# A narrower wait before the first projection, and the last token tile in two halves

### What is the reference?

```python
# x: (4, 512, 512) float32
x = x + 0.5 * ffn(layernorm(x), w_gate_up, w_proj)
x = x + attention(layernorm(x), w_qkv, w_proj, b_proj)   # linear attention, relu on q and k, 16 heads of 32
x = x + 0.5 * ffn(layernorm(x), w_gate_up, w_proj)

def ffn(x, w_gate_up, w_proj):        # weights rounded to -s, 0, s per group of 64 (s = mean |w|)
    gate, up = split(x @ ternary(w_gate_up).T)           # 2 x 2048 columns
    return rms_norm(silu(gate) * up) @ ternary(w_proj).T # 2048 -> 512
```

### Which lines change?

The first two projections wait for the use of pair 29, the last one in the `proj_ps` banks, where they waited for all 32. In the stretch of tiles 4 to 7, VectorE's `ffn_out` of the tile four before stands between the second and the third quarter of the low halves, where it stood behind all four quarters and `x_low`. The last tile's projection is made as two halves of 256 output columns, each of 32 matmuls into a bank of its own (64 matmuls in all where there were 32), and each half has its own addition on VectorE and its own store.

```diff
+LAST_THIRD = max(j for j in range(4 * EARLY) if j % 3 == 2)
...
+        def last_half(s):
+            return (proj_ps[:, FFN_USE[FFN_TILES - 1] % 2, 0:256], gate_ps[:, 0, 0:256])[s]
...
-            for i in range(FFN_TILES - 3, FFN_TILES):
+            for i in range(FFN_TILES - 3, FFN_TILES - 1):
                 store(i)
-            sp.wait_ge(out_stored, 16 * LAYER)
+            for s in range(2):
+                cols = slice(256 * s, 256 * s + 256)
+                sp.wait_ge(proj_used, FFN_USE[FFN_TILES - 1] + 1 + s + CREDIT)
+                sp.dma_start(out_v[BLOCKS - 1, TILES - 1][:, cols], x_tile(BLOCKS - 1, TILES - 1)[:, cols])\
+                  .then_inc(out_stored, 16)
+            sp.wait_ge(out_stored, 16 * (LAYER + 1))
...
+            def ffn_out_last():
+                use, tile = FFN_USE[FFN_TILES - 1], x_tile(BLOCKS - 1, TILES - 1)
+                for s in range(2):
+                    cols = slice(256 * s, 256 * s + 256)
+                    dve.wait_ge(proj_done, use + 1 + s)
+                    nc.vector.scalar_tensor_tensor(out=tile[:, cols], in0=last_half(s), scalar=FFN_OUT,
+                                                   in1=tile[:, cols], op0=ALU.mult, op1=ALU.add).then_inc(proj_used, 1)
...
                     h_low(i, q)
                     if i < 7 and q == 1:
                         ln_apply(2, i - 3)
+                    if i >= 4 and q == 1:
+                        ffn_out(i - 4)
                 if i < 7:
                     x_low(2, i - 3)
-                if i >= 4:
-                    ffn_out(i - 4)
...
-            ffn_out(FFN_TILES - 1)
+            ffn_out_last()
...
                 if i < 2:
-                    pe.wait_ge(up_used, 4 * EARLY + CREDIT)
+                    pe.wait_ge(up_used, LAST_THIRD + 1 + CREDIT)
...
+            def project_last():
+                use = FFN_USE[FFN_TILES - 1]
+                pe.wait_ge(proj_used, use + 1)
+                for s in range(2):
+                    for r in range(2):
+                        pe.wait_ge(hT_here[r], 16 * FFN_TILES)
+                        for j in range(HC):
+                            mm = nc.tensor.matmul(last_half(s),
+                                                  h_turned(FFN_TILES - 1)[:, r, j, :],
+                                                  down_w[:, j, 256 * s:256 * s + 256],
+                                                  start=(r + j == 0), stop=(r == 1 and j == HC - 1))
+                    mm.then_inc(proj_done, 1)
...
-            project(FFN_TILES - 1)
+            project_last()
```

### What does the profiler show before the change?

One profiled execution on the slowest core, in us unless ns is written; L12 is line 12 of the kernel. 1 busy time (PEld: TensorE's weight loads), 2 busy tenths in 40 slices (PEclk: granted clock), 3 DMA queues, 4 the chain that ended last, 5 costly groups with the idle time before them and its releaser, 6 DMA issues.

```text
span 889.1 us, 12467 instructions
## 1 busy us (share of the span) xinstructions
PE 874.6 (98%) x4704; PEld 415.5 (47%) x4704; DVE 472.0 (53%) x950; ACT 374.9 (42%) x736; POOL 72.7 (8%) x107
## 2 busy tenths in 40 slices
PE   6899999999999999999999999999999999999998
PEld 5544444444444444455555555444444444444443
DVE  7899997824245445535464737453333444433232
ACT  6877667545334445212121213253334443433331
POOL 3210001200000000100000000000000010000000
PEclk7999999999999999999999999999999999999999
DMA  9999609996435687523322304054433343332235
GB/s 281 137 171 134 84 0 164 198 201 136 96 75 132 113 167 157 92 49 48 47 50 27 70 15 81 13 93 68 95 76 72 72 72 72 71 72 60 60 68 133
DMA packets 251387, 84.96 MB, mean 96 GB/s; under 512 B 237888, under 2 KB 240448, under 8 KB 251328
## 3 DMA queue, kind: packets, MB, share of 16 engines
q1 hardware_dynamic: 242704, 70.54, 42.8%
q0 software_dynamic: 3872, 4.72, 3.8%
q10 hardware_dynamic: 4752, 8.91, 3.0%
HBM read 25.43 MB, written 4.19 MB: 33 GB/s over the span
## 4 chain that ended last, share of the span: by engine, by line
PE 94%; DMA 2%; DVE 1%; SPq 1%; ACT 1%; issue 1%; ACTq 0%; DVEq 0%
PE proj_ps L1141 25%; PE gate_ps L1127 22%; PE up_ps L1127 22%; PE gate_ps L1237 7%; PE up_ps L1237 7%; PE proj_ps L1151 5%; PE proj_ps L1127 3%; DMA att_w<-aw_hl 1%; SPq L395 1%; PE gate_ps L1166 1%; PE up_ps L1166 1%; PE sum_ps L1113 1%; PE proj_ps L1252 1%; DMA xs<-in_L_attn_x_dram 1%; DMA xs<-xn 0%
## 5 line engine op out<-in xcount | busy, mean ns | idle before, releaser
L1141 PE MATMUL proj_ps<-down_w,slots 128*128 128x512 bf16 x960 | 211.3, 379 | 0.0
L1127 PE MATMUL gate_ps<-gu_w,xT 128*128 128x512 bf16 (+1 forms) x904 | 203.6, 368 | 1.3 <-DMA xT<-xn 1.3
L1127 PE MATMUL up_ps<-gu_w,xT 128*128 128x512 bf16 (+1 forms) x904 | 203.3, 368 | 0.0
L835 DVE SCALAR_TENSOR_TENSOR slots<-up_ps,silu 128x512 f32<-128x512 f32 x118 | 81.5, 691 | 176.1 <-PE up_ps L1127 154.2
L1141 PEld LDWEIGHTS proj_ps<-down_w,slots 128*128 128x128 f16 x960 | 94.0, 98 | 113.0 <-DVE xs L857 0.2
L587 ACT ACTIVATE silu<-gate_ps 128x512 f32<-128x512 f32 x118 | 69.6, 590 | 166.9 <-PE gate_ps L1127 166.6
L1127 PEld LDWEIGHTS gate_ps<-gu_w,xT 128*128 128x128 f16 x904 | 86.7, 98 | 101.4 <-DMA xT<-xn 1.7
L1127 PEld LDWEIGHTS up_ps<-gu_w,xT 128*128 128x128 f16 x904 | 86.1, 98 | 99.1
L597 ACT ACTIVATE o_buf<-slots 128x512 f32<-128x512 f32 x128 | 80.6, 630 | 99.9 <-DVE slots L835 99.3
L857 DVE SCALAR_TENSOR_TENSOR xs<-proj_ps,xs 128x512 f32<-128x512 f32 x32 | 22.1, 691 | 136.7 <-PE proj_ps L1141 136.7
L848 DVE SCALAR_TENSOR_TENSOR slots<-slots,inv 128x512 f16<-128x512 f32 x124 | 91.0, 744 | 2.8 <-ACT slots L608 2.8
(11 more groups left out here) (105 smaller groups left out, 733.0 us busy)
## 6 DMA issues: line engine op xcount, KB each, us to landing
out_dram<-xs SPq DMA_DIRECT2D x16, 256.0 KB, 2.3
slots<-in_L_ffn_w_gate_up_dram ACTq DMA_DIRECT2D x6, 512.0 KB, 7.5
aw_raw<-in_L_attn_w_qkv_dram ACTq DMA_DIRECT2D x12, 256.0 KB, 2.7
aw_raw<-in_L_attn_w_qkv_dram SPq DMA_DIRECT2D x12, 256.0 KB, 3.0
xs<-in_L_attn_x_dram SPq DMA_DIRECT2D x2, 1024.0 KB, 8.1
slots<-slots SPq DMA_TRANSPOSE x76, 4.4
xs<-in_L_attn_x_dram ACTq DMA_DIRECT2D x1, 1024.0 KB, 12.0
aw_raw<-in_L_ffn_w_gate_up_dram POOLq DMA_DIRECT2D x4, 256.0 KB, 8.3
```

The lines of the kernel that those rows point to most:

```text
L835: nc.vector.scalar_tensor_tensor(out=h_rows(i, q), in0=bank(up_ps, j), scalar=gu_out(i), in1=silu_rows(j), op0=ALU.mult, op1=ALU.mult).the ...
L1127: mm = nc.tensor.matmul(bank(ps, j)[:, first:first + width], xT(m)[:, t, r, k, :], gu_w[:, k, c:c + width], start=(k + r == 0), stop=(k == ...
L1141: mm = nc.tensor.matmul(proj_ps[:, use % 2, :], h_turned(i)[:, r, j, :], down_w[:, j, :], start=(r + j == 0), stop=(r == 1 and j == HC - 1))
```

### How fast was the old version?

| What | Value |
|---|---|
| Median of three executions | 892.62 us (890.82 to 892.72) |
| Profiled execution, its time and its span | 890.9 us, 889.1 us |
| TensorE matmuls busy | 874.6 us (98%) |
| VectorE busy | 472.0 us (53%) |
| ScalarE busy | 374.9 us (42%) |
| Chain that ended last | PE 94%, DMA 2%, DVE 1%, SP queue 1%, ACT 1%, issue 1% |
| TensorE's granted clock, mean | 0.994 |
| Stores of one tile, 256 KB, issue to landing | 2.3 us (median) |

### What happened to the run time?

About level: a run takes 0.30% less time than it did.

The changed kernel takes 889.34 us (median of 8 executions, 888.24 to 891.33), beside 892.31 us for the kernel before (median of 8, 890.82 to 893.52). The ratio is 0.9970, with a 95% interval of 0.9959 to 0.9981, so the time fell by 0.2 to 0.4%. The bound of 0.2% between faster and same, a ratio of 0.998, lies just inside this interval, and the result counts as same. The profiled execution took 889.62 us. Its span is 887.82 us, where the kernel before had 889.07 us; these are the same spans as 887.8 and 889.1 us, to a hundredth.

What follows compares the result with a forecast made beforehand. The prediction took TensorE to bound the kernel at both places. It summed 0.97 us of wait, 0.3 of addition and 0.2 of store to about 1.5 us off 892.62, so 891.1 us, range 889.3 to 892.4.

Steps and rivals of the forecast that it cites:

- The wait at the first projection: Between the last early pair and the first projection: the 0.97 us wait of TensorE goes, counted whole.
- The moved addition: At the third projection: ffn_out, about 2.5 us earlier on VectorE, keeps a TensorE 0.97 us earlier from waiting for the bank.
- Narrow matmuls: Last projection: 64 matmuls of 256 columns take the same 6.9 us as 32 of 512; slower case 6.9 us more, chance 0.04.
- The tail: Behind the last matmul: half addition saves some 0.3 us, half store perhaps 0.2; the first half's lie under the second's matmuls.
- The sum: Whole kernel: 0.97 + 0.3 + 0.2, about 1.5 us of 892.62, or 0.17%, giving 891.1 us.
- The chances: Whole kernel, against a bound of 0.2% (1.8 us): faster 0.40, same 0.56, slower 0.04.

Runs made afterwards that it cites:

- the first part: Against the kernel before: first two projections wait for pair 29 alone, ffn_out stands between the low halves, end unchanged; 890.45 us, ratio 0.9986 (0.9974 to 0.9999).

### Why was the prediction right, and by how much?

**The main cause.** The kernel is faster because two waits on the chain that sets the end were cut, and TensorE, which bounds everything between them, passed the first cut on whole. At the first projection 1.13 us went, in the last tile and its tail 0.48 net, together 1.61 us of 892, or 0.18%. The two profiles of the changed kernel show 1.61 and 1.62 us less behind the last early pair, that is, behind the last gate and up products of the first eight tiles. With the shorter wait and the moved addition alone the profile was 1.13 us shorter there and the time 0.9986 of before (0.9974 to 0.9999). With the two halves of the last tile alone it was 0.49 us shorter and the time 0.9990 (0.9978 to 1.0001), which the times alone do not tell from no change.

**The wait at the first projection: right in kind, 0.16 us small.** The prediction said that the 0.97 us between the end of the last early pair and the first projection go whole. They did, and 0.16 us more. The term was measured from the wrong point. These are TensorE's lines around the first projection and around the third, from the timeline of the kernel before:

```profile
144.72 1.89 PE L1127 MATMUL up_ps<-gu_w,xs 128*128 128x512 bf16 x8
147.60 1.67 PE L1141 MATMUL proj_ps<-down_w,att_w 128*128 128x512 bf16 x7 [0.98 <-DVE slots L835]
...
157.74 3.83 PE L1141 MATMUL proj_ps<-down_w,att_w 128*128 128x512 bf16 x17
161.41 0.81 PE L1141 MATMUL proj_ps<-down_w,slots 128*128 128x512 bf16 x3
```

And these from the changed kernel, at its first projection:

```profile
145.10 1.89 PE L1148 MATMUL up_ps<-gu_w,xs 128*128 128x512 bf16 x8
146.83 2.54 PE L1162 MATMUL proj_ps<-down_w,att_w 128*128 128x512 bf16 x11
```

Eight matmuls without a wait take 1.73 us from start to start, 216 ns each, but a single one lasts 0.38 us in the profile, so the next starts 0.16 us before it ends. In the changed kernel the first projection starts 1.73 us behind the start of the eight. In the kernel before it started 2.88 us behind it: 1.15 us were lost, and the idle time counted from the end of the last matmul shows 0.98 of them. (The 1.13 us above count from the signal of that end, 0.02 us later.) At the third projection nothing was lost in the kernel before: 161.41 - 157.74 = 3.67 us is 17 steps of 216 ns. The prediction had it starting on time, and it did. The list of the weight loads does show a wait there:

```profile
161.24 13.65 PEld L1141 LDWEIGHTS proj_ps<-down_w,slots 128*128 128x128 f16 x64 [0.16 <-DVE xs L857]
```

That load still started 0.17 us before its matmul, and the matmuls kept their step, so this wait cost nothing.

**The moved addition: right, and it carries the first part.** The prediction said that a TensorE 0.97 us earlier would meet the addition that frees the bank, and that its new place prevents that. With the wait shortened and the addition left where it was, the third projection started 0.98 us late, the stretch to tile 8 was 0.16 us shorter than before, and the kernel took 0.9998 of the time before (0.9987 to 1.0009): nothing measurable. The removed wait had turned into the next one.

**Narrow matmuls: right.** The prediction held that 64 matmuls of 256 columns take what 32 of 512 take, 6.9 us, from the 56 ns step of 128-column matmuls. They took 7.00 us, 109 ns each at a granted clock of 1.00, the level of 2.4 GHz, and the stretch that ends with them grew by 0.08 us (710.52 to 710.60). The Trainium skill, page "TensorE: Matmul & The Clock Gate", section "Wait — 56ns, not 53.3ns?", puts the step of back-to-back matmuls at the full clock at the columns over 2.4 GHz plus about 2.5 ns. The trace agrees: an estimate by that rule is 109.2 ns for 256 columns and 215.8 for 512, so 6.99 us in place of 6.91, 0.08 us more.

**The tail: right in kind, and right in sum.** Half an addition took 0.42 us in place of 0.69 (0.27 saved; 0.3 forecast). Half a store ended 2.16 us behind its addition in place of 2.45 (0.29 saved; 0.2 forecast). With the narrow matmuls' 0.08 us taken off, the end gave 0.48 where 0.5 was forecast.

**The sum and the measured time.** The sum forecast was 1.5 us (891.1 us), and the profiles show 1.61. The first timing showed 3.0 us between the medians, a ratio of 0.9970 (0.9959 to 0.9981), and its 889.34 us lies only 0.04 us above the lower end of the range, 889.3. That it came so low, and still inside, is luck and not the mechanism: 1.61 us off 892.31 would be 890.7 us, a ratio of 0.9982, just outside that interval. Beside 35 executions of the kernel before, the same changed kernel came to 0.9986 (0.9976 to 0.9997), which holds 0.9982. The first timing's surplus is best read as the scatter of the opening, the part before the last early pair ends, and this is a reading, not shown execution by execution: only profiled ones can be cut there. In six profiled executions, of the kernel before, the changed one and its parts, the opening varies by 2.2 us, more than the change gains, and all of that arises before TensorE takes up token tile 6, the third of the second block, at 50 to 52 us. These are the lines of the chain there, in the changed kernel's two profiles; first the one that had the shorter opening:

```profile
46.68 4.26 DMA xs<-xn
50.94 0.05 issue
50.99 1.90 PE gate_ps L1148 x8
```

```profile
48.23 4.14 DMA xs<-xn
52.37 0.05 issue
52.42 1.90 PE gate_ps L1148 x8
```

In all six profiles 96.00 to 96.02 us lie between this point and the end of the last early pair. What differs is when it is reached, behind a DMA transpose and VectorE.

The granted clocks on record add a hint. Of the 35 executions of the kernel before, 9 have a mean granted clock of 0.990 or 0.998 and took 893.0 us on average; the other 26, at 0.992, 0.994 or 1.000, took 891.6. Of the changed kernel beside them 5 of 12 are of the first kind (891.4 us, the others 890.0), in its first timing 1 of 8. Within either kind the change gives 1.6 us, so part of what sets the two timings of the changed kernel apart is how many executions of each kind they hold. The groups are small, the split was made after the fact, and no profile of the first kind was taken, so where those lose their time stays open.

**The chances.** The step that was most in doubt was whether 1.5 us come out above or below 0.2% (1.8 us). The mechanism's size, 0.18%, lies just below that bound, on the side of same, to which the prediction gave the larger chance (0.56, and 0.40 to faster). On which side a measurement of eight executions falls was decided by the scatter.

### What carries over to other kernels?

A wait that counts all users of a set of buffers can often be narrowed to the last user of the one buffer that is needed. But look next at what frees the following buffer before counting the gain. Here the narrower wait alone left 0.16 us of 1.13 until an addition of 0.69 us was moved ahead of work for which TensorE did not wait. Price a wait of TensorE from start to start: idle time counted from the end of the last matmul left out 0.16 us here. Where the effect is smaller than the scatter of the executions, cut the profiles at common points of the chain. Between profiles of kernels with the same edit in a stretch, these stretches agreed within 0.02 us behind the opening; the times of one kernel lay up to 5 us apart.

### What did the runs show of the hardware?

From the matmul that waits for the transposed token tile 6, at 50 to 52 us, to the end of the last early pair, 96 us with matmuls, VectorE and ScalarE work and DMAs all running, six executions agreed within 0.02 us. The 710 us from tile 8 to the last matmul agreed to 0.01 us among kernels with the same last tile (710.52 and 710.60), and so did what stands behind the last matmul (3.16 us with one store of the tile, 2.59 to 2.60 with two halves). All the scatter that these six profiles show lies in the first 52 us.

Matmuls that each bring their own weight load kept a step of 109 ns at 256 columns (32 in 3.49 us) and 216 ns at 512 (96 in 20.73 us), at a granted clock of 1.00. Halving the last store's bytes, from 256 KB to 128 KB, took 0.29 us off the 2.45 us behind the addition.
